# A graph-network kernel: one normalisation on ScalarE, the neighbour sum added by VectorE, and node-feature loads issued earlier

**Profiler page.** The page is one execution under the profiler, slowest core; times in us unless marked ns, Lnnn a source line. Parts: engine busy times, 40 slices in busy tenths (PEclk is TensorE's granted clock), DMA queues, the critical chain, the costliest instruction groups (busy, mean ns, idle before and its releaser), DMA issues. The chain is left out here.

```text
span 4341.6 us, 74695 instructions
## 1 busy us (share of the span) xinstructions
PE 3376.4 (78%) x20129; PEld 2766.9 (64%) x20129; DVE 3057.4 (70%) x10711; ACT 1208.0 (28%) x2193; POOL 3015.6 (69%) x2218
## 2 busy tenths in 40 slices
PE   6768888869985549898888488888889958887654
PEld 1457777746675547777777355555589957777653
DVE  8868888846642239999999566666657758886654
ACT  0112222213310004444444244444400016665000
POOL 3687788878858857777776577777647775553787
PEclk9878888857755559999999677777755558888555
DMA  9545656653311125555555488888723332221222
GB/s 323 137 97 118 118 114 122 105 64 77 76 27 27 27 77 190 189 192 190 192 189 180 131 222 228 230 224 231 210 67 82 82 80 74 70 74 37 64 59 46
DMA packets 588378, 547.15 MB, mean 126 GB/s; under 512 B 431941, under 2 KB 477779, under 8 KB 587472
## 3 DMA queue, kind: packets, MB, share of 16 engines
q1 hardware_dynamic: 377645, 383.37, 31.2%
q0 software_dynamic: 185600, 85.32, 11.9%
q10 hardware_dynamic: 24994, 77.00, 5.4%
HBM read 334.90 MB, written 249.89 MB: 135 GB/s over the span
## 5 line engine op out<-in xcount | busy, mean ns | idle before, releaser
L1428 POOL DMA_INDIRECT l_x<-x_table,l_idx x400 | 511.6, 1279 | 211.6 <-issue 111.9
L521 POOL DMA_INDIRECT x_table<-l_tot,l_to x200 | 401.4, 2007 | 102.0 <-issue 57.5
L1211 POOL TENSOR_TENSOR n_c<-n_x,n_mean 128x768 f32<-128x768 f32 x196 | 287.9, 1469 | 232.2 <-PE n_pt L1278 140.2
L1832 POOL DMA_INDIRECT l_x<-out_dram,l_idx x200 | 250.0, 1250 | 186.3 <-issue 178.6
L616 PEld LDWEIGHTS l_plook<-deg_h,l_hot 128*125 128x125 f16 x3200 | 317.3, 152 | 92.3 <-issue 92.0
L616 PE MATMUL l_plook<-deg_h,l_hot 128*125 128x196 f16 x3200 | 326.3, 269 | 42.9 <-DVE l_sq L734 29.9
L1754 POOL DMA_INDIRECT out_dram<-l_U,end_i x200 | 263.3, 1316 | 135.8 <-issue 128.4
L503 POOL DMA_INDIRECT l_x<-in_x_dram,dst_i x200 | 250.7, 1254 | 139.3 <-DMA l_x<-in_x_dram,dst_i 75.6
L912 POOL DMA_INDIRECT out_dram<-l3b_o,l3b_idx x200 | 250.3, 1252 | 116.4 <-issue 109.1
L912 POOL DMA_INDIRECT agg_table<-l1b_h,l1b_idx x200 | 254.9, 1274 | 93.0 <-issue 92.0
L1214 POOL TENSOR_TENSOR n_c<-n_c,n_rstd 128x768 f32<-128x768 f32 x196 | 287.8, 1468 | 35.3 <-POOL n_c L1211 35.3
(11 more groups left out here) (279 smaller groups left out, 8850.9 us busy)
## 6 DMA issues: line engine op xcount, KB each, us to landing
n_x<-x_table SPq DMA_DIRECT2D x194, 384.0 KB, 3.1
x_table<-in_x_dram SPq DMA_DIRECT2D x16, 2343.8 KB
n_ag<-agg_table SPq DMA_DIRECT2D x97, 384.0 KB, 4.1
x_table<-n_x SPq DMA_DIRECT2D x97, 384.0 KB
f_table<-n_f ACTq DMA_DIRECT2D x97, 384.0 KB
n_ft<-f_table SPq DMA_DIRECT2D x97, 384.0 KB
out_dram<-n_x SPq DMA_DIRECT2D x97, 384.0 KB, 5.9
agg_table<-zeros ACTq DMA_DIRECT2D x48, 768.0 KB, 4.3
```

Source lines behind the costliest of these rows:

```text
L521: pool.indirect_dma_start(x1, bass.IndirectOffsetOnAxis(ap=to[g % R][:, u:u + 1], axis=0), TOT[g % R][:, u, :], None, compute_op=ALU.add). ...
L1211: pool.tensor_tensor(C[k][0:P, 0:G, :], src[at.slot][0:P, 0:G, :], over_row(T.mean, P, a, G), ALU.subtract).then_inc(s_d, 1)
L1428: pool.indirect_dma_start(X[at.slot][:, h * GT + u, :], None, table, bass.IndirectOffsetOnAxis(ap=idx[at.slot][:, h, u:u + 1], axis=0)).th ...
```

**Old kernel.**

- time, median of 3 runs: 4351.93 us (4330.48 to 4353.75)
- profiled execution: 4343.28 us, span 4341.6 us
- first node pass, about 1585 to 2415 us; in 2000 to 2100 us: PE 89.89, DVE 92.02, ACT 43.84, POOL 70.47 us busy of 100; granted clock 1.00; DMA share 0.58
- edge pass, about 2450 to 3150 us; in 2600 to 2700 us: PE 84.38, DVE 65.77, ACT 44.83, POOL 73.70 us busy of 100; granted clock 0.75; DMA share 0.82
- products with `Ws` (L1305), with the unit matrix (L1306): x1566 each, 306.1 and 308.3 us busy
- normalisations on GpSimd (L1211, L1214): x196 each, 1469 and 1468 ns each

**Computes.**

```python
h = jnp.maximum(_layernorm(x), 0.0)
# second layer
w = relu(edge_attr @ W1.T + b1) @ W2.T + b2
agg = segment_sum(w * h[src], dst, num_segments=100000)
x = x + relu(h @ Ws.T + bs + agg @ Wn.T + bn)
# third layer
h = jnp.maximum(_layernorm(x), 0.0)
f = relu(h @ W_node + b_node)
node_feat = gamma * (f - f.mean(0)) * rsqrt(f.var(0) + EPS) + beta
# message: the same kind of layer over [h[row], h[col], edge_feat]
x = x + segment_sum(message, col) + node_feat
```

**Modification.**

`x1` is normalised and rectified by eight ScalarE activations per block, one step later, with a scale and a shift per row; VectorE makes the shift. The products with the unit matrix go; VectorE adds `agg` out of PSUM into its own buffer, then makes `x2` of that in one operation over the block. In the edge pass both blocks' loads of `F` stand ahead of the waits for the finished rows and their stores.

```diff
@@ first node pass, SyncE
-                            free(sp, s_z, at, R)
+                            free(sp, s_x2, at, R)
...
@@ GpSimd
-                        if is_item(at, NB):
-                            normalise(at, norm[at.pair()], 0, X, C1, s_d1, s_c1, s_t1)
@@ ScalarE
-                            turned(o, pT1, H1, ACT.Relu, s_t1, s_z, s_h1)
+                            turned(o, pT1, H1, ACT.Copy, s_t1, s_z, s_h1)
...
+                        o = at.back(1)
+                        if is_item(o, NB):
+                            P, G = shape(o)
+                            k = o.pair()
+                            ready(act, s_m, o)
+                            free(act, s_t1, o, 2)
+                            for g in range(G):
+                                last = act.activation(C1[k][0:P, g, :], X[o.slot][0:P, g, :], ACT.Relu, bias=shift[k][0:P, g:g + 1], scale=norm[k].rstd[0:P, g:g + 1])
+                            last.then_inc(s_c1, 1)
@@ TensorE
-                            landed(pe, s_a, o)
...
-                                pe.matmul(pZ[0:P, g // 4, to], H1[o.pair()][:, g, 0:P], WsT[:, :], start=True, stop=False)
-                                last = pe.matmul(pZ[0:P, g // 4, to], ident[0:P, 0:P], AG[o.slot][0:P, g, :], start=False, stop=True)
+                                last = pe.matmul(pZ[0:P, g // 4, to], H1[o.pair()][:, g, 0:P], WsT[:, :], start=True, stop=True)
@@ VectorE
+                            landed(v, s_a, o)
                             for h, (g0, n) in enumerate(halves(G)):
-                                last = v.scalar_tensor_tensor(X2[o.slot][0:P, g0:g0 + n, :], pZ[0:P, h, 0:n * D].rearrange("p (g f) -> p g f", g=n), 0.0,
-                                                              X[o.slot][0:P, g0:g0 + n, :], ALU.max, ALU.add)
-                            last.then_inc(s_x2, 1)
+                                me.done(v.tensor_tensor(AG[o.slot][0:P, g0:g0 + n, :], pZ[0:P, h, 0:n * D].rearrange("p (g f) -> p g f", g=n), AG[o.slot][0:P, g0:g0 + n, :], ALU.add))
+                            me.settle()
+                            v.scalar_tensor_tensor(X2[o.slot][0:P, 0:G, :], AG[o.slot][0:P, 0:G, :], 0.0, X[o.slot][0:P, 0:G, :], ALU.max, ALU.add).then_inc(s_x2, 1)
...
+                            if is_item(at, NB):
+                                P, G = shape(at)
+                                free(v, s_c1, at, 2)
+                                me.done(v.scalar_tensor_tensor(shift[at.pair()][0:P, 0:G], T.mean[0:P, 0:G], -1.0, T.rstd[0:P, 0:G], ALU.mult, ALU.mult))
+                                me.settle()
                             v.sem_inc(s_m, 1)
@@ edge pass, SyncE
+                        for b in blocks(at):
+                            P, G = shape(b)
+                            free(sp, s_fa, b, R)
+                            sp_seen(sp)
+                            sp.dma_start(FT[b.slot][:, 0:G, 0:P], f_block(b, P, G)).then_inc(s_ft[b.slot], 16)
                         for b in blocks(at.back(2)):
                             P, G = shape(b)
                             sp.wait_ge(s_o, half_done(b, 1))
...
                         for b in blocks(at):
                             P, G = shape(b)
-                            free(sp, s_fa, b, R)
-                            sp_seen(sp)
-                            sp.dma_start(FT[b.slot][:, 0:G, 0:P], f_block(b, P, G)).then_inc(s_ft[b.slot], 16)
                             left(sp, s_on, b)
```

More of the change, by code:

```diff
@@ L1143, in build @@
             norm = [Norm(f"n1{k}", c, NP, 2 * NG) for k in range(2)]
+            shift = [sb(f"n1_shift{k}", [NP, NG], c=c) for k in range(2)]
             LAG = 3
@@ L1150, in build @@
             s_x, s_a, s_st, s_fst = ring_sems("n1_x_loaded"), ring_sems("n1_agg_loaded"), ring_sems("n1_stored"), ring_sems("n1_f_stored")
-            s_var, s_root, s_m, s_d1, s_c1, s_t1, s_h1, s_z, s_x2 = (sem(f"n1_{n}") for n in ("variances_ready", "roots_ready", "norms_ready", "c1_centred", "c1_ready", "c1_turned", "h1_ready", "z_made", "x2_ready"))
+            s_var, s_root, s_m, s_c1, s_t1, s_h1, s_z, s_x2 = (sem(f"n1_{n}") for n in ("variances_ready", "roots_ready", "norms_ready", "c1_ready", "c1_turned", "h1_ready", "z_made", "x2_ready"))
             s_d2, s_c2, s_t2, s_h2, s_f, s_fr, s_fs = (sem(f"n1_{n}") for n in ("c2_centred", "c2_ready", "c2_turned", "h2_ready", "f_made", "f_relu", "f_counted"))
```

**Effect.** Run time went up by 2.2%.

The changed kernel takes 4431.81 us (median of 4 runs, 4424.88 to 4448.11) against 4341.2 us for the kernel before (median of 4, 4329.38 to 4353.75): a ratio of 1.0215, 95% interval 1.0182 to 1.0249. It is slower by some 90 us where 45 us of gain were forecast. The profiled execution has a span of 4425.3 us, 83.7 us more than before.

A forecast was written before the change was run, and what follows sets the result against it. VectorE's own chain was taken to set the first node pass's step; in the edge pass, ScalarE's waits for F's loads held VectorE and the gathers. Sum: 4352 - 25 - 20 = 4307 us, range 4235 to 4385.

The forecast's parts named there:

- 25 us of gain in the first node pass: First node pass: 98 blocks, each 0.25 us shorter as VectorE's step falls from 8.2 to 7.95 us.
- ScalarE waits 139.8 us for F's loads, so earlier loads give back 20 us: Edge pass: earlier loads of F return a third of the gathers' 66.2 us wait, about -20 us.
- The cap by a DMA share of 82%: Edge pass: DMA engines are 82% busy, so the gain is no more than about 20 us.
- eight activations fit in ScalarE's 56% of idle time: First node pass: ScalarE's new activations, at most 2.5 to 3 us per block, fit in its idle time.
- The rival: First node pass: TensorE's clock falls to 0.76, its chain sets 8.6 us, +45 us, 4395 us; slower by over 0.5%: 0.18.
- VectorE's waiting for GpSimd: First node pass: L1170 and L1165 wait some 1.7 us per block for GpSimd; 1.6 us counted back.
- the new max-and-add: First node pass: VectorE's added operation over 768 columns, priced at 1.1 us as the two L1324 operations.
- VectorE's own step: First node pass: VectorE's chain sets the step, 8.2 + 1.35 - 1.6 = 7.95 us per block.

**Why the prediction was wrong.**

**The main cause.** The forecast was 25 us of gain in the first node pass and 20 in the edge pass; measured were 29 us of loss in the first (16 and 20 in two other executions of the same pass) and 58 in the second. Moving F's loads in front of the stores cost those 58 us of some 90: made alone in the kernel before it took 4408.6 us instead of 4350.2 (ratio 1.0126, 1.0086 to 1.0166), and with F's loads put back behind the stores the changed kernel took 4378.1 us. The edge pass is bound by SyncE's queue, which in 550 us waited 2.2 us for engines and 73.1 us for its own stores to land. In the old order a load of F was issued behind the stores, so its transfer and issue ran while they landed. In the new order there is nothing left to issue there: the waits for stores grew to 194.5 us, from 1.9 to 5.5 us per group, and each group's remaining loads, the target rows and edge attributes of the next one too, came late: TensorE's wait for the attributes grew from 26.5 to 110.7 us in 600. With both loads of F kept ahead of the waits but put behind the stores' issue the waits were 59.0 us and the pass 714 us, against 719 before and 777 changed.

**The step that failed in the edge pass** was "ScalarE waits 139.8 us for F's loads, so earlier loads give back 20 us". The wait did fall, to 14.2 us. But it was a wait in an engine with slack; what the gathers hung on, target rows and attributes, came off the same queue. I read the compute engines' waits and never the queue's own, where both the limit and what covered the wait could be seen. The cap by a DMA share of 82% was no help either: the share fell to 72% while the pass grew.

**The step that failed in the first node pass** was "eight activations fit in ScalarE's 56% of idle time", in a sum that held TensorE's granted clock at 1.00. The price of the activations was right: 2.96 us per block against an estimate of at most 2.5 to 3. Their place was not asked about. They make C1, the normalised block of `x1`, at the end of ScalarE's step, and the turn at the start of TensorE's next step needs it; behind it follow F's products on TensorE, then F's copy and the root on ScalarE, then the next C1. Over 600 us, 68.5 steps of 8.76 us, that is 2.96 (C1) + 1.37 (half of the turns, 188.5 us in all) + 2.73 (F's products, 187.1) + 1.26 (F's copy) + 0.30 (the root) = 8.62 us, nearly the whole step. ScalarE's idle time had been waiting inside such a chain, not room beside it. With C1 moved forward in ScalarE's step, ahead of F's copy, the pass took 787 us instead of 853.

**The rival was half right.** The prediction's strongest way to slower was a fall of the granted clock to 0.76 that makes TensorE's chain the step, 8.6 us. The clock did fall, to 0.77, and the step was 8.7 to 8.8 us; but the chain that set it was the one through C1. When every product with `Ws` was made twice, the clock was 1.00 and the pass 798 us with C1 where it stood: there the turns took 158.7 us and F's products 146.3 in 75 steps, so the same chain was 2.96 + 1.06 + 1.95 + 1.26 + 0.31 = 7.5 us, shorter than the step of 8.0 us. So at the lower clock this chain, 8.6 us, is longer than VectorE's step of 8.0 us, and at 1.00 it is not. With C1 earlier the clock also rose, to about 0.94, without a product more. Either remedy takes back the whole loss, so the 29 us do not divide into two shares; whether C1 earlier would do so at a clock that stays at 0.77 is not shown. The sum held the rival at nothing, and its chain lacked C1.

**What was right.** VectorE's waiting for GpSimd was read rightly: 1.68 us per block came back (L1170 from 1355 to 175 ns, L1165 from 683 to 187 ns) where 1.6 were counted. The Trainium skill, "SBUF — State Buffer", section "Who interferes with whom", says that a VectorE instruction with two SBUF inputs contends with a GpSimd instruction that reads SBUF; the trace agrees for L1165, which has two such inputs, and for the new max-and-add, which takes 957 ns at best and 1302 ns on average, where 1.1 us were forecast. L1170 has only one SBUF input, so that sentence does not cover it; it waited all the same, and more. VectorE's own step was forecast at 7.95 us; where VectorE set it, with C1 earlier, 75 steps took 600 us, 8.0 us. The gain in the first pass was there, 824 to 787 us, and the change's order on ScalarE, at the lower clock, hid it. The kernel with both remedies, C1 earlier and F's loads between the stores and their waits, was not run.

**What to carry to other kernels.**

Before a transfer is issued earlier, read the waits and the timeline of the queue that issues it: here, in a queue that waits for its own stores, two loads ahead of the stores covered nothing, and the same loads behind them covered their landing. Idle time of an engine is room for work only where the work's consumer is not the next thing that this engine waits for; follow the result of the added work to whoever needs it first. And if work is taken off TensorE, ask for the granted clock of what stays, when that lies in a chain.

**What was not expected of the hardware.**

Issuing a transfer on SyncE takes 0.33 us or several: the two stores of a group took 3.3 to 3.8 us to issue right behind the edge attributes' load, and 1.0 to 1.1 us behind F's loads, which then took 2.4 to 2.9 us themselves. These are the groups from 2780 to 2820 us; over 550 us the stores and F's loads together took some 4.2 us per group to issue in either order. The cost went to whatever was issued right behind that load; the order moved it and did not remove it. Why issuing takes so long there was not tried. The Trainium skill, "DMA: Bandwidth & Descriptors", section "Anatomy of one DMA — SWDGE (gpsimd) path", says that DMA engines do not wait on semaphores and that any such wait happens on the issuing sequencer before dispatch. That section is on GpSimd's path; on SyncE's queue the trace agrees: nothing was issued for 5 to 6 us while SyncE waited for its stores.

Doubling eight products of each block on TensorE (those with `Ws`) shortened the first node pass from 853 to 798 us, since the granted clock went from 0.77 to 1.00.

VectorE and GpSimd hold each other up in both directions: GpSimd's second operation took 1468 ns on average before, 1852 ns in the middle of the changed pass and 2033 ns with the normalised block of `x1` made earlier in ScalarE's step; in one step of the changed kernel it starts at 2011.19, while VectorE's max-and-add runs (2010.65 to 2011.83), and takes 1.96 us.
